# An eight-block kernel on eight cores: the first gated unit's rounding, and where the second attention's key work and the ternary scaling stand in the queues

## What was changed

In the gated unit ScalarE still adds the constant, but VectorE's subtraction, its two clips and the bf16 copy go: TensorE turns the f32 sums with the constant in them, and the copy out of PSUM (ScalarE for the rows, VectorE for the weights) takes it off and writes bf16. The first output, its silu and the product with up go tile by tile. The inverse factor comes from the reciprocal root directly and not by a reciprocal. The keys' bias addition, means and squares of block 5 move to later places in VectorE's queue, and their buffers move to memory of block 7; their turns and copies move from before the first feed-forward to its chunks 2 and 3, into bank 0, and the load of block 7's query weights waits for them. The ternary sums, steps, roundings and clips move into its chunks 0 and 1. The value-output products are placed anew among all this. The bias of the key and value products gets a semaphore of its own.

```diff
-        kf2, o = cut(R3, 0, [2, D])
-        cm2, o = cut(R3, o, [2, 128])
+        cm2, o = cut(R3, 0, [2, 128])
+        o = 4 * 2 * CW0
...
-        assert o <= 4 * F0 and TW_COLS[0] >= 2 * CW0
-        hs2, o = cut(R3, o, [2, H2, 64], f16)
-        vf2, o = cut(R3, o, [2, D])
-        tm2, o = cut(R3, o, [2, D])
-        assert o <= 4 * (F0 + 4 * 512)
+        assert o <= 4 * F0
+        kf2, vf2, tm2 = (k3[:, i, :].rearrange("p (a n) -> p a n", a=2) for i in range(3))
+        hs2 = wq3[:, 0, 0:1024].bitcast(f16).rearrange("p (k h r) -> p k h r", k=NK, h=H2)
...
-            load(bkv, "l2_bkv", s_in["kv"])
+            load(bkv, "l2_bkv", s_in["bkv"])
...
+                    sp.wait_ge(s_kT, NK)
                     load(wq3[:, :, :], "l3_q", s_in["k3"])
...
+            P.go(pool.memset(hs2[:, :, :, 48:64], 0.0))
+            P.do(pool.memset(ve2[:, :, :, :, :], 0.0))
...
-            P.go(pool.memset(hs2[:, :, :, 48:64], 0.0))
-            P.do(pool.memset(ve2[:, :, :, :, :], 0.0))
...
-                else:
-                    pe.wait_ge(s_ha, 1)
                 for k in range(2 - n):
                     for i in range(2):
+                        if n:
+                            pe.wait_ge(s_ha, i + 1)
                         src = xn[:, i, 128 * k:128 * k + 128] if n == 0 else ha[:, i, :]
...
-            def sq_ints(n):
-                kc = 2 - n
-                pe.wait_ge(s_qx, n + 1)
-                for k in range(kc):
+            def sq_ints_x(n):
+                pe.wait_ge(s_rx, n + 1)
+                for k in range(2 - n):
                     for i in range(2 - n):
                         at = k * 128 * (2 - n) + 128 * i
-                        m = turn(PS[0][:, :].bitcast(bf16)[:, at:at + 128], qb[:, i, 128 * k:128 * k + 128], idb[:, :])
+                        m = turn(PS[0][:, at:at + 128], qr[:, i, 128 * k:128 * k + 128], idf[:, :])
                 m.then_inc(s_tx, 1)
-                pe.wait_ge(s_qw, n + 1)
-                for k in range(kc):
+
+            def sq_ints_w(n):
+                pe.wait_ge(s_rw, n + 1)
+                for k in range(2 - n):
                     for i in range(2):
                         at = k * S + 128 * i
-                        m = turn(PS[1][:, :].bitcast(bf16)[:, at:at + 128], qb[:, 2 + i, 128 * k:128 * k + 128],
-                                 idb[:, :])
+                        m = turn(PS[1][:, at:at + 128], qr[:, 2 + i, 128 * k:128 * k + 128], idf[:, :])
                 m.then_inc(s_twi, 1)
...
-                pe.wait_ge(s_in["kv"], 48)
+                pe.wait_ge(s_in["kv"], 32)
...
-            def l2_turn_keys():
-                pe.wait_ge(s_ks, 2)
-                for k in range(NK):
-                    pe.wait_ge(s_vc, VO0 - 1 + k)
-                    for p in range(H2 // 2):
-                        m = turn(PS[5 + (VO0 + k) % 2][:, :].bitcast(f16)[:, 128 * p:128 * p + 128],
-                                 hs2[:, k, 2 * p:2 * p + 2, :].rearrange("p h r -> p (h r)"), idh[:, :])
-                    m.then_inc(s_kT, 1)
+            def l2_turn_keys(k):
+
+                if k == 0:
+                    pe.wait_ge(s_ks, 2)
+                    pe.wait_ge(s_rv, 1)
+                else:
+                    pe.wait_ge(s_kc, 1)
+                for p in range(H2 // 2):
+                    m = turn(PS[0][:, :].bitcast(f16)[:, 128 * p:128 * p + 128],
+                             hs2[:, k, 2 * p:2 * p + 2, :].rearrange("p h r -> p (h r)"), idh[:, :])
+                m.then_inc(s_kT, 1)
...
+            sq_ints_x(0)
             sq_spread(0)
-            sq_ints(0)
+            sq_ints_w(0)
             sq_mul(0)
+            sq_turn(1)
             l3_vo(0)
-            sq_turn(1)
+            sq_back(1)
             l3_vo(1)
+            sq_ints_x(1)
+            sq_spread(1)
+            sq_ints_w(1)
+            sq_mul(1)
             l3_vo(2)
-            sq_back(1)
-            ternary_sums()
+            l1_turn()
             l3_vo(3)
-            sq_spread(1)
-            sq_ints(1)
-            sq_mul(1)
-            l1_turn()
             l3_vo(4)
...
+                    if layer == 0 and c == 1:
+                        pe.wait_ge(s_vc, VO0)
...
+                    if layer == 0 and c == 1:
+                        ternary_sums()
+                    if layer == 0 and c in (2, 3):
+                        l2_turn_keys(c - 2)
...
-            l2_turn_keys()
             front()
...
-            pe.wait_ge(s_kc, 2)
             ffn(0)
...
+                    pe.wait_ge(s_ve, 3)
...
-            def sq_round(n):
+            def sq_round_x(n):
 
                 act.wait_ge(s_ix, n + 1)
                 w = 128 * (2 - n)
                 for i in range(2 - n):
                     A.go(act.activation(qr[:, i, 0:w], PS[0][:, i * S + 256 * n:i * S + 256 * n + w], ACT.Identity,
                                         bias=magic[:, 0:1], scale=sq[:, 16 + i:17 + i]), s_rx if i == 1 - n else None)
+
+            def sq_round_w(n):
                 act.wait_ge(s_iw, n + 1)
+                w = 128 * (2 - n)
...
-                A.go(act.activation(qt[:, 0:w], PS[0][:, :].bitcast(bf16)[:, 0:w], ACT.Copy), s_cx)
+                A.go(act.activation(qt[:, 0:w], PS[0][:, 0:w], ACT.Identity, bias=magic[:, 1:2]), s_cx)
...
-            def l2_copy_keys():
-                for k in range(NK):
-                    act.wait_ge(s_kT, k + 1)
-                    A.go(act.activation(kt2[:, :, 128 * k:128 * k + 128], PS[5 + (VO0 + k) % 2][:, :].bitcast(f16)
-                                        .rearrange("p (a s) -> p a s", a=H2 // 2), ACT.Copy), s_kc)
+            def l2_copy_keys(k):
+                act.wait_ge(s_kT, k + 1)
+                A.go(act.activation(kt2[:, :, 128 * k:128 * k + 128], PS[0][:, :].bitcast(f16)
+                                    .rearrange("p (a s) -> p a s", a=H2 // 2), ACT.Copy), s_kc)
 
             sq_scale(0)
             l1_bias()
-            sq_round(0)
+            sq_round_x(0)
+            sq_round_w(0)
+            sq_copy_ints(0)
             sq_copy_steps(0)
-            sq_copy_ints(0)
-            act.wait_ge(s_hu, 1)
-            A.go(act.activation(ha, hu[:, :, 0:128], ACT.Silu), s_sl)
-            ternary_magnitudes()
+            for i in range(2):
+                act.wait_ge(s_hu, i + 1)
+                A.go(act.activation(ha[:, i, :], hu[:, i, 0:128], ACT.Silu), s_sl)
+            l1_exp()
+            sq_scale(1)
             l3_copy_vo(0)
-            sq_scale(1)
-            l1_exp()
+            sq_round_x(1)
+            sq_round_w(1)
+            sq_copy_ints(1)
+            sq_copy_steps(1)
             l3_copy_vo(1)
-            sq_round(1)
             l3_copy_vo(2)
-            sq_copy_steps(1)
-            sq_copy_ints(1)
-            ternary_round(0)
-            l3_copy_vo(3)
             l1_copy_attention()
-            ternary_round(1)
-            l3_copy_vo(4)
 
...
+                        if layer == 0 and c == 0:
+                            ternary_round(0)
+                            ternary_round(1)
                         if layer == 0 and c < 2:
                             ternary_ints(c)
+                        if layer == 0 and c in (2, 3):
+                            l2_copy_keys(c - 2)
...
-                        if layer == 0 and copied == 0:
-                            act.wait_ge(s_ve, 3)
...
-            l2_copy_keys()
             act.wait_ge(s_rp, 1)
...
+            l3_copy_vo(3)
+            l3_copy_vo(4)
+            ternary_magnitudes()
             ffn(0)
...
+                if c == 0:
+                    act.wait_ge(s_ve, 3)
...
+            def weight_maxima(at, n, w):
+
+                m = V.go(dve.tensor_reduce(sq[:, at:at + n], w, AX.X, ALU.max, apply_absolute_value=True))
+                dve.wait_ge(s_dve, m)
+                V.do(dve.tensor_scalar(sq[:, at:at + n], sq[:, at:at + n], EPS, None, ALU.max))
+                V.do(dve.reciprocal(sq[:, at:at + n], sq[:, at:at + n]))
...
                 y = rsqrt(ax, kc)
+                V.go(dve.tensor_scalar(si_, y, 1.0 / RSQ, 1.0 / EPS, ALU.mult, ALU.min), s_fx)
                 V.do(dve.scalar_tensor_tensor(out=s, in0=ax, scalar=1.0 / RSQ, in1=y, op0=ALU.mult, op1=ALU.mult))
                 V.do(dve.tensor_scalar(s, s, EPS, None, ALU.max))
-                V.go(dve.reciprocal(si_, s), s_fx)
...
-                if n == 0:
-                    l2_key_means()
...
-            def sq_clip(n):
-                w, nx = 128 * (2 - n), 2 - n
-                dve.wait_ge(s_rx, n + 1)
-                qx, qw = qr[:, 0:nx, 0:w], qr[:, 2:4, 0:w]
-                V.go(dve.tensor_scalar(qx, qx, MAGIC, 127.0, ALU.subtract, ALU.min))
-                dve.wait_ge(s_rw, n + 1)
-                m = V.go(dve.tensor_scalar(qw, qw, MAGIC, 127.0, ALU.subtract, ALU.min))
-                dve.wait_ge(s_dve, m)
-                V.go(dve.tensor_scalar(qb[:, 0:nx, 0:w], qx, -127.0, None, ALU.max), s_qx)
```

(55 more changed lines are left out.)

## The program it belongs to

```
# block 1: gated unit, weights from two side inputs, int8 products (smooth quantisation)
def quant_linear(x, w):
    s = max(sqrt(colmax|x| / colmax|w|), EPS);  xs, ws = x / s, w * s
    x_q = clip(round(xs / x_step), -127, 127);  w_q = clip(round(ws / w_step), -127, 127)
    return x_q @ w_q.T * x_step * w_step.T            # step = rowmax / 127
gate, up = split(quant_linear(x, gate_up));  x += quant_linear(silu(gate) * up, down)
# block 2: routed feed-forward, 14 experts of width 176, two a row, and a shared one of 352
# block 3: one attention over the context; block 4: up and down products,
#          rows in int8 steps, weights ternary: clip(round(w / s), -1, 1) * s, s = mean|w|
# block 5: attention of 16 heads of 16; keys normalised over each head, from a 256-row context
# block 6: fp8 product; block 7: attention, 16 heads of 128; block 8: routed feed-forward, 8 experts
```

## The kernel as it stood

| | |
|---|---|
| time, median of 3 | 216.04 us (215.1 to 222.25) |
| profiled execution: its own time, its span | 215.06 us, 212.9 us |
| busy: PE, DVE, ACT, POOL | 75%, 64%, 44%, 44% of the span |
| chain that ended last, by engine | PE 49%, DVE 31%, ACT 9%, issue 4%, DMA 3% |
| loads | 26.20 MB, 318 to 344 GB/s from slice 3 to slice 15 |

### Its profile

The page is one execution under the profiler, slowest core; times in us unless marked ns, Lnnn a source line. Parts: engine busy times, 40 slices in busy tenths (PEclk is TensorE's granted clock), DMA queues, the critical chain, the costliest instruction groups (busy, mean ns, idle before and its releaser), DMA issues.

```text
span 212.9 us, 2490 instructions; the slowest of 8 cores (208.7 to 212.9 us)
## 1 busy us (share of the span) xinstructions
PE 159.4 (75%) x769; PEld 102.5 (48%) x769; DVE 137.1 (64%) x400; ACT 92.7 (44%) x189; POOL 94.7 (44%) x106
## 2 busy tenths in 40 slices
PE   0574693669999969887763545736998999859995
PEld 0332452446677747553431233512466775424583
DVE  2867859766218964757899798572169965078440
ACT  2022377746422122668576475130369642123330
POOL 2532299990049999055484999940130100000000
PEclk9999679787899999987998555585699999988999
DMA  5999999999999997000000000000000000000000
GB/s 109 269 332 318 336 320 338 344 324 338 342 319 316 338 320 245 3 0 0 0 0 0 3 0 3 0 2 0 0 0 0 5 0 0 0 0 3 0 0 25
DMA packets 6204, 26.35 MB, mean 124 GB/s; under 512 B 1072, under 2 KB 2224, under 8 KB 4784
## 3 DMA queue, kind: packets, MB, share of 16 engines
q1 hardware_dynamic: 6192, 26.20, 38.3%
HBM read 26.07 MB, written 0.13 MB: 123 GB/s over the span
## 4 chain that ended last, share of the span: by engine, by line
PE 49%; DVE 31%; ACT 9%; issue 4%; DMA 3%; SPq 2%; DVEq 0%; ACTq 0%
PE PS L705 9%; PE PS L523 6%; PE PS L734 4%; PE PS L995 4%; DMA R<-in_l_bkv 3%; DVE R L1802 3%; PE PS L1040 3%; PE PS L1049 3%; PE PS L815 2%; DVE R L1781 2%; PE PS L828 2%; PE PS L1016 2%; SPq L344 2%; PE PS L703 2%; PE PS L702 2%
## 5 line engine op out<-in xcount | busy, mean ns | idle before, releaser
L705 PE MATMUL PS<-R,xt 128*128 128x352 f32 (+1 forms) x72 | 25.9, 511 | 1.4 <-ACT kt L1145 1.4
L477 POOL TENSOR_TENSOR R<-R 128x512 f16<-128x512 f32 x18 | 22.8, 1264 | 1.4
L523 PE MATMUL PS<-idf,R 128*128 128x128 f32 x109 | 17.5, 284 | 4.3 <-DVE R L1795 2.0
L476 POOL CAST R<-R 128x512 f16<-128x512 f32 x18 | 12.9, 717 | 14.2 <-DMA R<-in_w_gu 13.2
L705 PEld LDWEIGHTS PS<-R,xt 128*128 128x128 f32 x72 | 14.6, 207 | 9.6 <-issue 4.3
L523 PEld LDWEIGHTS PS<-idf,R 128*128 128x128 f32 x109 | 13.0, 143 | 11.8 <-issue 4.2
L1185 ACT ACTIVATE R<-PS,ln 128x352 f32<-128x352 f32 (+1 forms) x12 | 7.2, 598 | 21.0 <-PE PS L705 17.5
L1669 DVE SCALAR_TENSOR_TENSOR R<-R,rt,PS 128x176 f32<-128x176 f32 (+1 forms) x22 | 8.4, 423 | 11.8 <-ACT R L1185 11.7
L485 POOL TENSOR_TENSOR kr<-kr,half 128x4 f32<-128x4 f32 x8 | 8.3, 1035 | 15.4 <-DVE kr L1694 15.4
L504 POOL TENSOR_TENSOR qr<-qr,half 128x4 f32<-128x4 f32 x4 | 4.0, 1010 | 22.9 <-DVE qr L1845 22.9
L734 PE MATMUL PS<-R 128*128 128x256 f32 x52 | 12.7, 390 | 0.5 <-ACT R L1197 0.5
(11 more groups left out here) (343 smaller groups left out, 391.6 us busy)
## 6 DMA issues: line engine op xcount, KB each, us to landing
R<-in_w_gu SPq DMA_DIRECT2D x8, 704.0 KB, 26.2
R<-in_w_gu SPq DMA_DIRECT2D x4, 1024.0 KB, 10.8
R<-in_w_dn SPq DMA_DIRECT2D x2, 1408.0 KB, 25.5
wo<-in_l_o SPq DMA_DIRECT2D x1, 2048.0 KB, 16.3
wq<-in_l_q SPq DMA_DIRECT2D x1, 2048.0 KB, 16.0
R<-in_w_dn SPq DMA_DIRECT2D x1, 2048.0 KB, 11.4
wv<-in_l_v SPq DMA_DIRECT2D x1, 1024.0 KB, 11.1
wk<-in_l_k SPq DMA_DIRECT2D x1, 1024.0 KB, 13.6
```

The lines of the kernel that those rows point to most:

```text
L476: P.do(pool.tensor_copy(hi, raw3(i)))
L477: P.do(pool.tensor_tensor(lo, raw3(i), hi, ALU.subtract), s_wl)
L523: return pe.transpose(dst, src, ident)
L705: m = pe.matmul(bank, xt[:, k, :], wgu[:, c, part, k, :], start=(k == 0), stop=(k == KD - 1))
```

## Measured

Run time went down by 2.2%.

| | before | after |
|---|---|---|
| time, median | 215.12 us (213.72 to 222.25, 10 runs) | 210.43 us (208.84 to 211.76, 10 runs) |
| ratio | | 0.9782, 95% interval 0.9738 to 0.9827 |
| profiled execution, its span | 215.06, 212.9 us | 210.74, 208.9 us |
| spans of the eight cores | 208.7 to 212.9 us | 202.8 to 208.9 us |

The account below looks back on a forecast made before the run. Bound by VectorE's chain of small steps until FFN0, inside it by TensorE to the sixth chunk, then VectorE. FFN0 7.7 us earlier, 5 to 6 returned: net 2 to 2.5, so 213.5 us, between 209.5 and 217.0.

Parts of the forecast that it names:

- The bias load and the first quantisation: Ahead of FFN0: TensorE, not behind the bias load, starts about 1.8 us sooner; the first quantisation shortens by about 2.2 net.
- The second quantisation: Ahead of the first block's addition: without attention scaling, ternary step and clip, with two fewer factor steps, some 2.5 us less.
- From that addition to FFN0: First block's addition to FFN0: ternary rounding and key copy gone, worth 3.1 us; value-output products and a turn take 2 back.
- the four terms: Gains ahead of FFN0: 1.8 us (bias load), 2.2 (first quantisation), 2.5 (second), then 3.1 less 2; FFN0 7.7 earlier.
- First silu 3 us late: Start of FFN0: ScalarE's two product copies, two magnitudes and table load precede the first silu, some 3 us late.
- Second silu behind the ternary chain: Inside FFN0: second silu waits for sums, steps, roundings, cast; chunk 3 begins near 14 us, before 9.5; key turns 1.0 each.
- Handed back in all: Inside FFN0: the late silus and key turns return 5 to 6 us of the 7.7 us earlier start.
- Net: Whole kernel: gain of about 2 to 2.5 us; faster by over 2% 0.25, within 2% 0.70, slower 0.05.
- That the loads don't bind: Whole kernel: the loads, busy to about 84 us, keep their total and don't bind.
- The other side: Inside FFN0: longer silu waits and key turns held by GpSimd's later keys cost 9 us against 7.7: 217.5 us; slower 0.05.

## Looking back

### Why the prediction was right in its mechanism and short in its sizes

The main cause of the measured gain: the first feed-forward (FFN0) starts 11.1 us earlier (45.98 to 34.86, median of the cores), because the serial chain of the gated unit is shorter and no longer shares its queues with other blocks' work. Of it, 7.1 us are handed back inside that feed-forward, where the moved work now stands, and 4.0 reach the end (207.41 to 203.45). The runs separate the parts of the early start: with the gated unit's part alone (the constant kept through the f32 turns, no clips, the first output tile by tile) it was 2.5 us, with the ternary work put back ahead of FFN0 6.3, with the key work put back 2.2, with everything 11.1. In time, the gated unit's part alone, with keys and ternary work left where they were, already gives a ratio of 0.9816 against 0.9782 for the whole change. What the moves add to it is 0.7 us by the ratios and 2.0 by one execution of each (205.44 to 203.45), and the intervals overlap, so their net worth isn't resolved.

The prediction was a gain of 2 to 2.5 us, 213.5 us in all, between 209.5 and 217.0. It named this mechanism, an early start of FFN0 that is mostly handed back in it. The measured 210.43 us lies near the low end of its range, and the ratio's interval (0.9738 to 0.9827) has a gain of 2% in it, of which the prediction had given 0.25 to a larger and 0.70 to a smaller one. Its steps, in order:

- **The bias load and the first quantisation** (that TensorE would start 1.8 us sooner without waiting for the bias load, and that the first quantisation would shorten by 2.2): its first row maximum came 2.4 earlier and the stretch to its product 2.5 shorter. Right.
- **The second quantisation** (2.5 us less without attention scaling, ternary step and clip on VectorE): from its scaling to its product it shrank from 8.2 to 5.3 us, 2.9; another 0.7 came from the part between the two, with the silu tile by tile. So the first block was added 8.5 us earlier, not 6.5.
- **From that addition to FFN0** (3.1 us less without a rounding and the key copies, but 2 taken back by value-output products on TensorE): it shrank from 6.2 to 3.6 us, 2.6 and not 1.1. On the slowest core, whose granted clock was 1.00 there, the turn of the rows waited 0.8 us for those products; seven of the eight cores took 3.6. So FFN0 started 11.1 earlier, not 7.7, and of the four terms this one was mis-sized most, by 1.5.
- **First silu 3 us late**, as ScalarE's copies and magnitudes stand ahead of it: it came 8.25 us after FFN0's start, before 4.33, so 3.9. In a kernel in which ScalarE did them while it waited between the router's two exponentials, the silu came at 5.0; but the product of gate and up behind it moved by only 1.1. The forecast left out the second bound, VectorE's router (its small steps from the logits to the experts' weights), which rose from 4.9 to 7.6 us because GpSimd's key work now runs beside it. With the key work put back ahead of FFN0 the router took 4.9 again. With GpSimd's scaling of the keys left out, in the kernel with the moved copies, the product came 1.4 sooner still and the kernel took 207.1 us.
- **Second silu behind the ternary chain**, so that chunk 3 (the fourth) begins near 14 us after the start, before 9.5: it began 14.9 after on the slowest core. With the second silu put ahead of the ternary roundings FFN0 took 40.9 us from its first matmul to its addition, not 43.0. Right, though chunk 3 came only 1.1 sooner, as the late first product bounds it next. The two key turns cost 0.6 us each and not 1.0.
- **Handed back in all** (5 to 6 us): 5.5 by the sixth silu (11.1 less 5.5 is 5.6), and 1.5 more behind it. VectorE's conversion of block 6's fp8 weights sat behind the sixth silu as before and took 8.2 us, before 7.7, and the last down group took 4.39 us on the slowest core, before 2.86, at a lower granted clock (a mean of 0.76 on it from 73 to 80 us, before 1.00 from 78 to 83). The forecast ended its sum at chunk 3.
- **Net**: 4.7 us by the medians of 10 runs, 4.0 in the traces. The early start was undersized by 3.4 and the hand-back by 1 to 2. The two errors point opposite ways, and that they took part of each other off is luck; with the hand-back as forecast the gain would have been missed by more.
- **That the loads don't bind**: GpSimd's splitting of block 8's weights still waited for the same load (to near 61 us on the slowest core of both traces), but nothing on the chain did. Right.
- **The other side** (217.5 us, were the silus to wait longer and the key turns to be held by GpSimd's late keys): it did not come. On the slowest core the key turns ran at 47.7 and 52.9 us, where GpSimd's keys were ready by 41.6.

### What to carry to other kernels

Work moved off a serial chain must land where its new queue has slack: here three queues took it (ScalarE before the silu, VectorE before the product, GpSimd beside the router) and gave back 7.1 of 11.1 us. By the ratios the gated unit's part, which moved nothing of other blocks, gained nearly as much alone; by its one trace half as much. Halves of such a change can be worth less than none: with the keys alone put back, or the ternary work alone, the kernel took about as long as before (no gain, and a ratio of 0.993). Before moving work to GpSimd's time, look for small VectorE ops that run then; whether they wait depends on the kind of both ops.

### What the runs showed of the hardware

**Small VectorE ops wait out some GpSimd ops.** In the changed kernel's router, ops on 14 elements took up to 1.08 us. The timeline, start and length, of the slowest core:

```profile
37.05 0.23 DVE L1577 SCALAR_TENSOR_TENSOR rt<-PS,ln,rt 128x14 f32<-128x14 f32 x1
...
37.59 0.35 DVE L1581 SCALAR_TENSOR_TENSOR rt<-rt 128x14 f32<-128x14 f32 x1
...
37.99 1.12 POOL L434 TENSOR_TENSOR k<-k,cst 128x512 f32<-128x512 f32 x1
38.18 0.96 DVE L1583 TENSOR_SCALAR rt<-rt 128x14 f32<-128x14 f32 x1
...
39.17 0.61 POOL L435 CAST wq<-k 128x512 f16<-128x512 f32 x1
...
39.42 0.17 DVE L1585 TENSOR_REDUCE rt<-rt 128x1 f32<-128x14 f32 x1 [0.28 <-ACT rt L1214]
...
40.42 1.16 POOL L437 TENSOR_TENSOR wq<-k,wq 128x512 f16<-128x512 f32 x1
40.52 1.08 DVE L1588 TENSOR_TENSOR rt<-rt,cst 128x14 f32<-128x14 f32 x1
...
41.66 1.50 POOL L443 TENSOR_SCALAR k<-k 128x512 f32<-128x512 f32 x1
...
42.87 0.17 DVE L1590 TENSOR_TENSOR rt<-rt,cst 128x14 f32<-128x14 f32 x1
```

L1583 ends at 39.14 and GpSimd's L434 at 39.11; L1588 at 41.60 and L437 at 41.58. With GpSimd quiet the same ops took 0.23 and 0.17. Not every op was held. L1577, with an input in PSUM, took 0.23, and the sum L1585 took 0.17 beside GpSimd's cast. Beside GpSimd's scaling L443 none of the seven router ops that began in its 1.50 us was held: L1590, the same kind of op on the same tiles as L1588, took 0.17 and not 1.08. With the ternary work put back, though, one of those seven took 0.66 beside L443 on six of the eight cores, and ended with it. The Trainium skill, page "SBUF — State Buffer", section "SBUF: two separate sides", says that VectorE and GpSimd share a port pair which is an exclusive lock and no split of bandwidth: between a GpSimd op and a VectorE op that runs in a two-port mode, or has two SBUF inputs while GpSimd's reads SBUF, the one that starts first keeps the pair for its whole instruction. The trace agrees for the held ops and for L1577 and L1585. For L1590 it does not (0.17 us, inside the 1.50 us of L443), and no run here shows why; GpSimd's recorded times are rough.

The same shows in large ops. On core 5 of the changed kernel GpSimd's splits (a cast and a subtraction of 128x512 in turn) began only at 64.38 us, and VectorE's conversion of the fp8 weights had them beside it for its end alone; on core 5 of before they ran all through. One op of it in both, after and then before:

```profile
64.28 0.42 DVE L1642 TENSOR_SCALAR R<-R 128x512 f32<-128x512 int32 x1
```

```profile
72.14 1.37 DVE L1635 TENSOR_SCALAR R<-R 128x512 f32<-128x512 int32 x1
```

The whole conversion took 5.2 us on that core, against 7.9 to 8.7 on the other seven. The splits wait for a load, so a load that landed later made this stage shorter.

**The clock level at the same point differs between cores.** Cores 3 and 7 of the changed kernel, from 30 to 34 us (length, busy time and count of PE, PEld, DVE, ACT, POOL, then the granted clock, DMA share and GB/s):

```profile
30.00:34.00 4.00, 3.39 (x21) 2.87 (x21) 2.81 (x10) 1.96 (x4) 3.87 (x1) 1.00 0.95 331
```

```profile
30.00:34.00 4.00, 3.39 (x12) 2.56 (x13) 2.38 (x7) 1.20 (x4) 3.37 (x1) 0.50 0.96 310
```

Core 7 was at the lower of the two levels, 1.2 GHz, in that stretch and core 3 at 2.4 GHz; from 24 to 30 us core 3 had had a mean of 0.50, with TensorE busy for 5.25 of the 6 us, and core 7 of 0.60, busy for 4.26. The same four matmuls of a value-output product took 1.92 us on core 7 and 1.03 on core 3, and FFN0 started 5.2 us after the first block's addition there, 3.6 here. In the profiled executions the spans of the cores spread over 6.1 us after the change and 4.2 before it, so the slowest core gains less surely than the middle one.
